# Edge attention on one core: the transposed equality matrices come from TensorE transposes, not from stored lines of positions

### Which function is being tuned?

```python
K, Q, V = ((x @ W + b).reshape(-1, 8, 64) for W, b in ((Wk, bk), (Wq, bq), (Wv, bv)))
att = einsum('mhd,mhd->mh', Q[receivers], K[senders]) / sqrt(64)
att = exp(att + 3.0 - att.max())
att = att / segment_sum(att, receivers)[receivers]
agg = segment_sum(att[..., None] * V[senders], receivers)
out = agg.reshape(-1, 512) @ Wff + bff
```

### What was edited?

Five edits:
- `sameT` is no longer made from lines. PE transposes the four 128x128 matrices of `same` of the group into `pd` (`turn`), and ACT copies the 512 columns to bf16 (`turned`). The spread, its lines, `ones1`, `neg`, the distance and the Relu of the transposed side are gone.
- `turn(q + 1)` stands on PE in the step with `k == 1`, ahead of the maxima; the spread stood in the step with `k == 0`. `turned(q + 1)` stands on ACT in the step with `k == 2`, behind the messages.
- `same` is made two groups ahead and has a ring of five, not three.
- The transposes of `keep.loc`, its copy on ACT, its store and `mid_loc_l` are gone from the first stage.
- On DVE the wait for the slots and the copy to `keep.loc` stand behind the last mixer tile and the products that close the stage.

```diff
@@ front0, DVE
-                vec.wait_ge(s_slot, 16)
-                vec.tensor_copy(keep.loc[:], keep.slot[:, :, 1]).then_inc(s_loc, 1)
                 mix(NT - 1)
                 vec.wait_ge(s_kv, NT)
...
+                vec.wait_ge(s_slot, 16)
+                vec.tensor_copy(keep.loc[:], keep.slot[:, :, 1]).then_inc(s_loc, 1)
                 vec.wait_ge(s_loc, 1)
@@ front0, ACT
-                act.wait_ge(s_turn, 1)
-                act.activation(loc_l[:], tph[0:ST // 4, :].rearrange("c (k p) -> c k p", k=4), ACT.Copy).then_inc(s_loc_l, 1)
                 mix(NT - 1)
@@ front0, PE
-                pe.wait_ge(s_loc, 1)
-                pe.wait_ge(s_xhT, NT)
-                for k in range(4):
-                    ins = pe.transpose(tph[0:ST // 4, P * k:P * (k + 1)], keep.loc[:, ST // 4 * k:ST // 4 * (k + 1)], keep.ident[:])
-                ins.then_inc(s_turn, 1)
@@ attend0, SP
-                sp.dma_start(neg[:], io["neg"][:, :]).then_inc(s_num, 16)
                 sp.dma_start(numbers, io["numbers"][:, :]).then_inc(s_num, 16)
...
-                for q in range(G):
-                    line_in(q)
@@ attend0, ACT
-                def distancesT(q):
-                    act.wait_ge(s_bc, q + 1)
-                    need(act, s_sameT, q)
-                    act.activation(awayT, pd[:], ACT.Abs, bias=neg[:]).then_inc(s_awayT, 1)
-
-                def equalsT(q):
-                    act.wait_ge(s_awayT, q + 1)
-                    need(act, s_mm, 4 * (q - T + 1))
-                    act.activation(sameT[:, q % T, :], awayT, ACT.Relu, scale=-1.0, bias=1.0).then_inc(s_sameT, 1)
+                def turned(q):
+                    act.wait_ge(s_turn, q + 1)
+                    need(act, s_mm, 4 * (q - TS + 1))
+                    act.activation(sameT[:, q % TS, :], pd[:], ACT.Copy).then_inc(s_sameT, 1)
...
+                for q in range(2):
+                    for a in range(4):
+                        distances(q, a)
+                    equals(q)
+                    if q == 0:
+                        turned(0)
                 for t in range(ST + MESSAGE):
                     q, k = divmod(t, 4)
-                    if k == 0 and q + 1 < G:
-                        distancesT(q + 1)
-                    if k == 1 and q + 1 < G:
-                        equalsT(q + 1)
                     if k == 2 and 0 <= q - 1 < G:
                         exps(q - 1)
                     if MESSAGE <= t < ST + MESSAGE:
                         message(t - MESSAGE)
-                    if q < G:
-                        distances(q, k)
+                    if k == 2 and q + 1 < G:
+                        turned(q + 1)
+                    if q + 2 < G:
+                        distances(q + 2, k)
                         if k == 3:
-                            equals(q)
+                            equals(q + 2)
@@ attend0, PE
-                def spread(q):
-                    pe.wait_ge(s_line[q % NL], 16 * (q // NL + 1))
-                    need(pe, s_awayT, q)
-                    pe.matmul(pd[:], ones1[:], line[:, q % NL, :], start=True, stop=True).then_inc(s_bc, 1)
+                def turn(q):
+                    pe.wait_ge(s_same, q + 1)
+                    need(pe, s_sameT, q)
+                    for k in range(4):
+                        ins = pe.transpose(pd[:, P * k:P * (k + 1)], same[:, q % T, k, :], keep.ident[:])
+                    ins.then_inc(s_turn, 1)
...
-                    if k == 0 and q + 1 < G:
-                        spread(q + 1)
                     if t < ST:
...
                         expand(t, node[k])
+                        if k == 1 and q + 1 < G:
+                            turn(q + 1)
```

More of the change, by code:

```diff
@@ L310, in front0 @@
         s_put = [s.sem(f"placed{h}") for h in range(SORT_AHEAD)]
-        s_slot, s_loc, s_turn, s_line_out, s_loc_l = (s.sem(n) for n in (
-            "slots", "locals", "locals_turned", "local_lines_out", "local_lines"))
+        s_slot, s_loc = s.sem("slots"), s.sem("locals")
         s_q_in = [s.sem(f"queries_in{k}") for k in range(2)]
@@ L815, in attend0 @@
     with Stage(nc, "s0") as s:
-        R, NL, T, VH = 12, 2, 3, H // 2
+        R, T, TS, VH = 12, 5, 3, H // 2
         MESSAGE, SUM, ADD, LEAD = 7, 8, 9, 4
@@ L819, in attend0 @@
         free = keep.free
-        same = free[:, 0:3 * D].rearrange("p (r a n) -> p r a n", r=T, a=4)
-        away, awayT = free[:, 3 * D:4 * D].rearrange("p (a n) -> p a n", a=4), free[:, 4 * D:5 * D]
+        same = free[:, 0:T * D].rearrange("p (r a n) -> p r a n", r=T, a=4)
+        away = free[:, 5 * D:6 * D].rearrange("p (a n) -> p a n", a=4)
         numbers, nident = free[:, 6 * D:6 * D + P], free[:, 6 * D + P:6 * D + 2 * P]
         kv = s.sb("kv", [P, R, D + ACCW])
-        line, ones1 = free[0:1, 5 * D:6 * D].bitcast(BF16).rearrange("p (k n) -> p k n", k=NL), s.sb("ones1", [1, P], BF16)
-        sameT = s.sb("sameT", [P, T, D], BF16)
-        neg, empty = s.sb("neg", [P, 1]), s.sb("empty", [P, ST])
+        sameT = s.sb("sameT", [P, TS, D], BF16)
+        empty = s.sb("empty", [P, ST])
         att = s.sb("att", [P, 4, 4 * H + 1])
@@ L831, in attend0 @@
         s_const, s_init, s_num = s.sem("constants"), s.sem("prepared"), s.sem("node_numbers")
-        s_line = [s.sem(f"line{j}") for j in range(NL)]
         s_g = [s.sem(f"gathered{k}") for k in range(R)]
-        s_bc, s_awayT, s_sameT, s_mm, s_prod, s_att = (s.sem(n) for n in (
-            "destinations", "distancesT", "sameT", "expanded", "edge_products", "scores"))
+        s_turn, s_sameT, s_mm, s_prod, s_att = (s.sem(n) for n in (
+            "turned", "sameT", "expanded", "edge_products", "scores"))
         s_mask, s_col, s_max, s_low, s_shift, s_exp, s_fade = (s.sem(n) for n in (
@@ L853, in _ @@
             def _(sp):
-                sp.dma_start(neg[:], io["neg"][:, :]).then_inc(s_num, 16)
                 sp.dma_start(numbers, io["numbers"][:, :]).then_inc(s_num, 16)
-                lines = io["loc_l"].rearrange("(q a) p -> q (a p)", a=4)
-                def line_in(q):
-                    need(sp, s_bc, q - NL + 1)
-                    sp.dma_start(line[:, q % NL, :], lines[q:q + 1, :]).then_inc(s_line[q % NL], 16)
-                for q in range(G):
-                    line_in(q)
             @block.gpsimd
@@ L1010, in message @@
                     ins.then_inc(s_last, 1)
-                distancesT(0)
-                equalsT(0)
-                act.wait_ge(s_const, 3)
+                act.wait_ge(s_const, 2)
+                for q in range(2):
[4 more added lines that the diff above has]
+                        turned(0)
                 for t in range(ST + MESSAGE):
                     q, k = divmod(t, 4)
-                    if k == 0 and q + 1 < G:
-                        distancesT(q + 1)
-                    if k == 1 and q + 1 < G:
-                        equalsT(q + 1)
                     if k == 2 and 0 <= q - 1 < G:
@@ L1042, in expand @@
                     need(pe, s_prod, t - 1)
-                    mine = sameT[:, t // 4 % T, P * (t % 4):P * (t % 4 + 1)]
+                    mine = sameT[:, t // 4 % TS, P * (t % 4):P * (t % 4 + 1)]
                     for k in range(2):
@@ L1066, in _ @@
                 node = owned(nc, mybir.EngineType.PE, keep, 0)
-                spread(0)
+                turn(0)
                 for t in range(ST + SUM):
                     q, k = divmod(t, 4)
-                    if k == 0 and q + 1 < G:
-                        spread(q + 1)
                     if t < ST:
@@ L2953, in layouts @@
         "empty": np.tile(np.array([0, 2 * P - 1], np.int32), (P, ST)),
-        "neg": -np.arange(P, dtype=f)[:, None],
         "numbers": bc(np.arange(P, dtype=f)),
```

10 lines of the change are left out of this document (2 added, 8 removed).

### What did one profiled run look like?

How to read it: one execution, slowest core, us unless ns; L and a number is a source line. 1 busy time by engine, 2 the same in 40 slices (tenths; PEclk the granted TensorE clock), 3 DMA queues, 4 the chain that set the end, 5 groups by cost and what they waited for, 6 DMA issues and landing times. The chain is left out here.

```text
span 4484.5 us, 68349 instructions
## 1 busy us (share of the span) xinstructions
PE 3971.6 (89%) x17822; PEld 2245.4 (50%) x17885; DVE 3430.3 (76%) x9345; ACT 2710.4 (60%) x7150; POOL 2821.3 (63%) x2744
## 2 busy tenths in 40 slices
PE   8999968889888899699568999998989999999958
PEld 3456635555555444466444444444445555555543
DVE  8524439999999977577728888888888888888873
ACT  3223328888888811233437777777777777777720
POOL 3777767777777611032417777777777777777600
PEclk9999979999999999799779999999999999999978
DMA  5342238888888621576768999999999999999853
GB/s 187 118 147 68 70 100 259 257 258 258 258 256 259 220 84 47 191 235 192 246 245 216 222 220 224 223 226 220 221 226 225 221 226 222 223 224 227 174 182 128
DMA packets 361556, 897.21 MB, mean 200 GB/s; under 512 B 60367, under 2 KB 112574, under 8 KB 360921
## 3 DMA queue, kind: packets, MB, share of 16 engines
q0 software_dynamic: 209424, 663.87, 56.7%
q1 hardware_dynamic: 140927, 208.96, 14.2%
q10 hardware_dynamic: 10842, 20.21, 1.2%
HBM read 672.18 MB, written 221.11 MB: 199 GB/s over the span
## 5 line engine op out<-in xcount | busy, mean ns | idle before, releaser
L2152 POOL DMA_INDIRECT mid_acc<-m_out,m_il x416 | 688.5, 1655 | 151.0 <-issue 103.1
L2142 POOL DMA_INDIRECT m_drow<-mid_drow,m_ig x416 | 419.2, 1008 | 261.7 <-issue 114.8
L2551 PE MATMUL m_pws<-m_w_s,m_hid 32*128 32x512 f32 x832 | 466.9, 643 | 118.7 <-DVE m_msg L2228 92.0
L869 POOL DMA_INDIRECT s_kv<-mid_kv_rows,keep_slot x440 | 427.9, 972 | 214.5 <-PE s_pm L1063 167.3
L1063 PE MATMUL s_pm<-s_kv,keep_free 128*128 128x260 f32 x1760 | 474.5, 392 | 73.2 <-ACT s_kv L1009 70.1
L419 POOL DMA_INDIRECT mid_slots<-sort_rec,f_row x416 | 422.6, 1016 | 141.5 <-issue 95.1
L2559 PE MATMUL m_pm<-m_msg,m_same 128*128 128x512 f32 x832 | 481.5, 661 | 12.5 <-ACT m_out L2378 12.0
L2441 PEld LDWEIGHTS m_pip<-keep_ident,m_drow 128*128 128x128 f32 x2496 | 362.6, 201 | 240.3 <-issue 196.9
L2142 POOL DMA_INDIRECT m_srow<-mid_srow,m_ig x416 | 402.6, 968 | 126.8 <-issue 123.1
L2552 PE MATMUL m_pwf<-m_w_f,m_hid 32*128 32x512 f32 x832 | 471.1, 648 | 0.0
L1009 ACT ACTIVATE s_kv<-s_kv 128x64 f32<-128x64 f32 x1760 | 461.5, 334 | 0.0
(11 more groups left out here) (399 smaller groups left out, 8856.0 us busy)
## 6 DMA issues: line engine op xcount, KB each, us to landing
mid_ys<-e_y SPq DMA_DIRECT2D x57, 256.0 KB, 3.3
e_line<-in_src_lines POOLq DMA_DIRECT2D x52, 256.0 KB, 4.4
m_line<-in_src_lines SPq DMA_DIRECT2D x104, 128.0 KB, 6.0
m_xT<-mid_xhT SPq DMA_DIRECT2D x100, 128.0 KB
g_a<-mid_acc SPq DMA_DIRECT2D x50, 256.0 KB, 3.9
keep_w<-in_w SPq DMA_DIRECT2D x16, 512.0 KB, 8.7
s_kv<-mid_kv_rows,keep_slot POOLq DMA_INDIRECT x440, 5.3
mid_slots<-sort_rec,f_row POOLq DMA_INDIRECT x416, 2.1
```

Source lines behind the costliest of these rows:

```text
L869: pool.indirect_dma_start(kv[:, t % R, :], None, io["kv_rows"], bass.IndirectOffsetOnAxis(ap=keep.slot[:, t, 0:1], axis=0),).then_inc(s_g[ ...
L2142: pool.indirect_dma_start(row, None, table, bass.IndirectOffsetOnAxis(ap=ig[:, n, t:t + 1], axis=0),).then_inc(s_g[t % S], 16)
L2152: pool.indirect_dma_start(io["acc1"][k % NACC], bass.IndirectOffsetOnAxis(ap=il[:, t:t + 1], axis=0), out[:, k % R, :], None, compute_op=A ...
L2551: pe.matmul(pws[k % 2][:], hid[lanes, par, 0:P], w_s2[lanes, :], start=True, stop=True)
```

### How fast was the old version?

| | us |
|---|---|
| median of 3 runs | 4509.43 (4505.63 to 4518.85) |
| profiled execution, its own time | 4487.24 |
| its span | 4484.5 |
| PE busy | 3971.6 (89%) |
| DVE busy | 3430.3 (76%) |
| POOL busy | 2821.3 (63%) |
| ACT busy | 2710.4 (60%) |
| wait of DVE for the slots, first stage | 34.30 |
| attention stage, from its first DVE instruction to the next stage's | 646.72 to 1565.03 |

### Did it help?

The kernel now needs 0.66% less time.

The changed kernel takes 4479.36 us (median of 3 runs, 4476.58 to 4483.73) against 4509.43 before: ratio 0.9934, 95% interval 0.9915 to 0.9954. Twelve more runs of it beside 29 of the kernel before gave 4478.66 against 4503.06, ratio 0.9951 (0.9931 to 0.9970). So by the medians it is faster by 24 to 30 us (by the second ratio by 22, with an interval from 14 to 31), where the forecast said 13.8. The gain lies beyond the 0.3% that the prediction took as what a measurement can tell.

What follows compares the result with a forecast made beforehand. Stages run serially; two loops close the attention period at 8.22 us, and GpSimd's multiply holding VectorE's mask decides. -13.9 + 0.5 + 1.2 - 1.6 = -13.8 gives 4495.6 us; own range 4489 to 4500, widened for rivals to 4456 to 4503.

Steps and rivals of the forecast that it cites:

- Last tile before the slots: End of first stage, VectorE: the last mixer tile no longer stands behind the wait for the slots, so attention starts earlier; -13.9 us.
- The +0.5 for a store beside the tile: First stage: the last tile now runs beside GpSimd's indirect stores, costing one store delay; +0.5 us (0 to +1).
- Positions' lines, loads, "neg": Removing 110 line loads and the "neg" load from SP's queue, where nothing waits: nothing; transposes and copy counted under the last tile.
- Start of the attention stage: From the attention stage's beginning to its first expansion: 6.1 us instead of 4.9; +1.2 us (0 to +2.5).
- Spread out, turn in: Attention groups: VectorE's expansion wait goes, but GpSimd's multiply holds the mask, period 8.20 to 8.22; -1.6 us (-4 to 0), naively -38.
- Turn hidden: Attention groups, TensorE: the turn's 0.44 us of transposes fits into about 1.0 to 1.3 us of room.
- the slower rival: Attention stage: the turn's transposes take up to 1.96 us and make TensorE the bound; +70 us, 4565; chance 0.05.
- the rival "in between": Attention stage: GpSimd's multiply start moves, so some groups find the mask free; half the full gain, -32, 4477; chance 0.10.
- the other loop: Attention group: shift, exponentials, messages, sums, spread and expansion through TensorE to VectorE's product, closed at the 8.22 us period.

### Why was the prediction right, and where it was short?

- **Last tile before the slots (-13.9).** Right: 648.4 to 634.5 at equal arrival of the slots. The reordering alone gives 9.9 of it; the rest needs the transposes, copy and store to be gone, which the prediction counted in. The +0.5 for a store beside the tile can't be told apart, as the slots' arrival wanders by 8 us between executions; two stores beside it, at 602.68 and 606.76, took 1.23 and 1.19 us, where the last ones take 0.96 or 0.97.
- **Positions' lines, loads, "neg" (nothing).** Right for the loads, by the run with 110 smaller ones.
- **Start of the attention stage (+1.2).** Right: from its first instruction to its first product 7.2 us (634.5 to 641.7), 6.0 before (646.8 to 652.8, and 648.4 to 654.4).
- **Spread out, turn in (-1.6, not -38).** The mechanism is right in each of its steps: no wait for the expansion left, mask 0.16 behind the multiply, 0.53 long, VectorE going on 0.61 after the multiply began. The period is 8.19 in the group shown and 8.20 in the median, against a forecast of 8.20 to 8.22. The stage fell by 2.8 although its start took 1.2 longer, so the term came out at -2.8 - 1.2 = -4.0, the lower end of its range. Moving the mask alone then gave 20.7 us, which shows the cause. The Trainium skill's page "SBUF — State Buffer", section "Who interferes with whom", would have the two instructions exclude each other for their whole length. In the trace VectorE went on 0.61 us after the start of a multiply that is recorded as 0.63 long: this agrees. It doesn't cover the run with the mask before the product, where the mask started first and was still long (0.35 us for 0.19); there the measurement decides.
- **Turn hidden.** Right: 0.44 us for four, 0.67 idle left, and doubled it costs the stage 2 to 3 us. The same skill's page "TensorE: Matmul & The Clock Gate", "Part 4: PE-mode transpose", has 275 ns for one in context. The trace agrees on one: the median record of a transpose in the turn lasts 273 ns. But they follow each other every 0.11 us, so four take 0.44 and not four times 275, and adding up such durations, as the estimate for the slower rival did, gave too much.
- **What failed is the scope of the sum.** It took every stage that the change doesn't touch to stay as it was, and it had no term for the stages behind the attention stage. They gave 11 us: -9.9 in the transforms and -1.1 between. With them the steps make -13.9 - 2.8 - 1.1 - 9.9 = -27.7; what the prediction had terms for made -16.7, against -13.8 (or -14.3 without the +0.5). I could not have read from the trace of before that the instruction transfers would move, but it does show a stage in which a wait depends on them: 3.6 us beside one, 2.3 without.
- **Luck.** The forecast of its own mechanism was 4495.6, with a range of 4489 to 4500. The measured 4479.36 is 10 us below that range. It lies in the stated 4456 to 4503 only because that range was widened for the rivals, and it lands almost on the 4477 of the rival "in between". That rival's mechanism did not happen: the mask was held in 98 of 110 groups, and the missing 11 us came from later stages.

### What carries over to other kernels?

When a visible wait has been taken away and the period stays, look for instructions that have grown longer: an instruction that another engine's instruction holds up showed as duration here, not as a wait (0.53 us for 0.18), and moving it by one place can be worth more than removing the visible wait (20.7 us of the stage here, against 2.8). Try such a move again after each change: here it cost 12.7 us where the other loop was still closed. And split the measured difference by stages in several traces before explaining it: here 10 of 28 us lay in a stage whose code the change had not touched, and one stage that wandered by 24 us hid nearly all of the gain in the two traces first compared.

### What did the runs show that I had not expected?

- A stage can run differently in two programs whose code for it is the same: 4.9 or 6.1 to 6.5 us for the landing of a 1280-KB store, 197 to 200 or 208 to 211 us for the stage.
- In that stage the wait for the stores was 3.0 to 3.9 us where an instruction transfer fell beside them (20 places) and 2.3 to 2.4 where none did (36).
- TensorE idle for 3.10 us came back at a granted clock of 0.50; idle for 1.72 us at the same place it came back at 1.00. In another block idle for 1.71 us was also followed by the lower level.
- A 128x32 VectorE instruction that takes 0.19 us alone took 0.35 when GpSimd's multiply started some 0.32 us behind its start. It ended as that multiply began. The cause is open.
